# Local attention: probabilities divided by their sums ahead of their transposition, and the output built already transposed

## The edit

`exps` now also writes each row's sum to `den` (`accum_out`). VectorE divides `p` itself by that sum, in two instructions of 128x512, ahead of TensorE's transposition; the two 128x256 divisions of the result are gone. `values` swaps its operands: the values are the loaded weights and the transposed probabilities stream, so its result has head dimensions in its partitions, as the projection needs it. `turn_out` goes, ScalarE copies bank 7 to `ot` directly in the same turn as the product, and each engine's order of jobs changes as shown. The two halves of `values` stand together, ahead of `turn_qk`.

```diff
--- before.py
+++ after.py
@@ -1176,13 +1176,13 @@
     v = [arena.f32(HEADS, VW) for _ in range(R4)]
     vs = [arena.f32(HEADS, VW) for _ in range(R4)]
     negtop, rden = arena.f32(HEADS), arena.f32(HEADS)
+    den = [arena.f32(HEADS) for _ in range(2)]
     p = [arena.f32(HEADS, P) for _ in range(2)]
     pt = arena.f32(HEADS, P)
-    o = arena.f32(PAIRS, 2, DH)
     ot = arena.f32(PAIRS, P)
 
     s = {n: sem(f"l{layer}_{n}") for n in (
-        "clear zeros ht0 ht qk0 v0 sq ss clip rn t1 rot qk turned qt kt v s top e den norm pt pta o ot0 ot y "
+        "clear zeros ht0 ht qk0 v0 sq ss clip rn t1 rot qk turned qt kt v s top e den norm pt pta o ot y "
         "out").split()}
     s_h = [sem(f"l{layer}_h{r}") for r in range(R4)]
     s_x = [sem(f"l{layer}_x{r}") for r in range(R4)]
@@ -1356,33 +1356,24 @@
                 pe.wait_ge(s["qt"], after)
                 pe.wait_ge(s["kt"], after)
                 for j in range(2):
-                    pe.wait_ge(s["e"], HEADS * n + PAIRS * (j + 1))
+                    pe.wait_ge(s["norm"], 2 * n + j + 1)
                     for c in range(PAIRS):
                         last = nc.tensor.transpose(bank[3 + j][:, P * c:P * (c + 1)], p[r % 2][:, PAIRS * j + c, :], identf)
                     last.then_inc(s["pt"], 1)
 
-            def values(q, r, j):
+            def values(q, r):
                 n = R4 * q + r
-                pe.wait_ge(s["pta"], 2 * n + j + 1)
-                if j == 0:
-                    pe.wait_ge(s["v"], n + 1)
-                    pe.wait_ge(s_vs[r], 32 * (q + 1))
-                    pe.wait_ge(s["out"], n)
-                else:
-                    pe.wait_ge(s["norm"], 2 * n + 1)
+                pe.wait_ge(s["pta"], 2 * n + 2)
+                pe.wait_ge(s["v"], n + 1)
+                pe.wait_ge(s_vs[r], 32 * (q + 1))
+                pe.wait_ge(s["out"], n)
                 for c in range(PAIRS):
                     for w, rows in ((0, vs), (1, v)):
-                        last = nc.tensor.matmul(
-                            bank[7][DH * w:DH * (w + 1), VW * c:VW * c + DH + 1],
-                            pt[:, PAIRS * j + c, DH * w:DH * (w + 1)], rows[r][:, 2 * c + j, 0:DH + 1],
-                            start=True, stop=True, tile_position=(0, DH * w))
+                        for j in range(2):
+                            last = nc.tensor.matmul(
+                                bank[7][DH * j:DH * (j + 1), P * c + DH * w:P * c + DH * (w + 1)], rows[r][:, 2 * c + j, 0:DH],
+                                pt[:, PAIRS * j + c, DH * w:DH * (w + 1)], start=True, stop=True, tile_position=(0, DH * j))
                 last.then_inc(s["o"], 1)
-
-            def turn_out(q, r):
-                pe.wait_ge(s["norm"], 2 * (R4 * q + r) + 2)
-                for c in range(PAIRS):
-                    last = nc.tensor.transpose(bank[7][:, P * c:P * (c + 1)], o[:, c, :, :], identf)
-                last.then_inc(s["ot0"], 1)
 
             def project_out(q, r):
                 pe.wait_ge(s["ot"], R4 * q + r + 1)
@@ -1392,11 +1383,10 @@
                 last.then_inc(s["y"], 1)
 
             def turn(q, r):
-                for k, what, more in ((2, scores, ()), (0, turn_out, ()), (1, turn_probs, ()), (5, transpose_stream, ()),
-                                      (0, project_out, ()), (5, project_qk, ()), (1, values, (0,)), (3, turn_qk, ()),
-                                      (4, project_v, ()), (1, values, (1,))):
+                for k, what in ((2, scores), (1, turn_probs), (5, transpose_stream), (0, project_out), (5, project_qk), (1, values),
+                                (3, turn_qk), (4, project_v)):
                     if staged(q, r, k):
-                        what(*staged(q, r, k), *more)
+                        what(*staged(q, r, k))
 
             pe.wait_ge(s["clear"], CLEARED)
             turns(pe, turn)
@@ -1421,7 +1411,7 @@
                 n = R4 * q + r
                 act.wait_ge(s["v0"], n + 1)
                 if later(q):
-                    act.wait_ge(s["o"], 2 * (n - 3))
+                    act.wait_ge(s["o"], n - 3)
                     act.wait_ge(s_vs[(r + 1) % R4], 32 * (q + (r + 1) // R4))
                 nc.scalar.activation(v[r][:, :, 0:DH], bank[2].rearrange("p (h d) -> p h d", d=DH), ACT.Copy)\
                     .then_inc(s["v"], 1)
@@ -1447,24 +1437,24 @@
                 for c in range(PAIRS):
                     h = PAIRS * j + c
                     nc.scalar.activation(p[r % 2][:, h, :], bank[5 + j][:, P * c:P * (c + 1)], ACT.Exp,
-                                         bias=negtop[:, h:h + 1]).then_inc(s["e"], 1)
+                                         bias=negtop[:, h:h + 1], accum_out=den[r % 2][:, h:h + 1]).then_inc(s["e"], 1)
 
             def probs_copy(q, r, j):
                 n = R4 * q + r
                 act.wait_ge(s["pt"], 2 * n + j + 1)
-                act.wait_ge(s["o"], 2 * n)
+                act.wait_ge(s["o"], n)
                 nc.scalar.activation(pt[:, PAIRS * j:PAIRS * (j + 1), :], bank[3 + j].rearrange("p (c t) -> p c t", c=PAIRS),
                                      ACT.Copy).then_inc(s["pta"], 1)
 
             def out_copy(q, r):
                 n = R4 * q + r
-                act.wait_ge(s["ot0"], n + 1)
+                act.wait_ge(s["o"], n + 1)
                 act.wait_ge(s["y"], n)
                 nc.scalar.activation(ot, bank[7].rearrange("p (c t) -> p c t", c=PAIRS), ACT.Copy).then_inc(s["ot"], 1)
 
             def turn(q, r):
-                for k, what, more in ((0, out_copy, ()), (1, probs_copy, (0,)), (5, stream_copy, ()), (1, probs_copy, (1,)),
-                                      (2, exps, (0,)), (2, exps, (1,)), (5, squares, ()), (3, keys, ()), (3, queries, ()),
+                for k, what, more in ((1, probs_copy, (0,)), (5, stream_copy, ()), (1, probs_copy, (1,)), (2, exps, (0,)),
+                                      (2, exps, (1,)), (5, squares, ()), (1, out_copy, ()), (3, keys, ()), (3, queries, ()),
                                       (4, values_copy, ())):
                     if staged(q, r, k):
                         what(*staged(q, r, k), *more)
@@ -1512,15 +1502,12 @@
 
             def normalize(q, r, j):
                 n = R4 * q + r
-                dve.wait_ge(s["o"], 2 * n + j + 1)
-                dve.wait_ge(s["ot0"], n)
+                dve.wait_ge(s["e"], HEADS * n + PAIRS * (j + 1))
                 part = slice(PAIRS * j, PAIRS * (j + 1))
-                out = bank[7][:, 0:PAIRS * VW].rearrange("p (c d) -> p c d", d=VW)
-                nc.vector.reciprocal(rden[:, part], out[:, :, DH]).then_inc(s["den"], 1)
+                nc.vector.reciprocal(rden[:, part], den[r % 2][:, part]).then_inc(s["den"], 1)
                 dve.wait_ge(s["den"], 2 * n + j + 1)
-                nc.vector.tensor_tensor(o[:, :, j, :], out[:, :, 0:DH],
-                                        rden[:, part].unsqueeze(2).broadcast_to([P, PAIRS, DH]), ALU.mult)\
-                    .then_inc(s["norm"], 1)
+                nc.vector.tensor_tensor(p[r % 2][:, part, :], p[r % 2][:, part, :],
+                                        rden[:, part].unsqueeze(2).broadcast_to([P, PAIRS, P]), ALU.mult).then_inc(s["norm"], 1)
 
             def finish(q, r):
                 dve.wait_ge(s["y"], R4 * q + r + 1)
@@ -1529,8 +1516,8 @@
                 nc.vector.tensor_tensor(outs[r], bank[7][:, 0:D], xs[r], ALU.add).then_inc(s["out"], 1)
 
             def turn(q, r):
-                for k, what, more in ((2, maxima, (0,)), (2, maxima, (1,)), (4, norms, ()), (0, finish, ()),
-                                      (1, normalize, (0,)), (5, products, ()), (1, normalize, (1,))):
+                for k, what, more in ((1, normalize, (0,)), (1, normalize, (1,)), (2, maxima, (0,)), (2, maxima, (1,)), (4, norms, ()),
+                                      (0, finish, ()), (5, products, ())):
                     if staged(q, r, k):
                         what(*staged(q, r, k), *more)
```

## The computation

```python
# local attention, one of two layers; B=4, N=1024, 8 heads of 64, window 64
q, k = rotary_xpos(l2norm(q) * qs, l2norm(k) * ksc)
bq = q.reshape(b, h, w, WINDOW, d) * QK_SCALE
bk, bv = (look_around(bk), look_around(bv))   # the window before and the own one
sim = jnp.einsum('bhwid,bhwjd->bhwij', bq, bk)
mask = (i < j) | (i > j + WINDOW) | (j == -1)
sim = jnp.where(mask, -jnp.finfo(sim.dtype).max, sim)
attn = jax.nn.softmax(sim, axis=-1)
out = jnp.einsum('bhwij,bhwjd->bhwid', attn, bv)
o = out.reshape(b, h, n, d).transpose(0, 2, 1, 3).reshape(b, n, INNER)
x = x + o @ wo
...
```

## Where the time went without the edit

| | |
|---|---|
| median of 3 runs | 2498.03 us (2496.15 to 2499.47) |
| the profiled execution, its own time | 2496.33 us |
| its span in the trace | 2494.4 us |
| layer one's local attention, stretch read | 856 to 1115 us |
| PE, DVE, ACT, POOL busy in that stretch of 259 us | 254.11, 183.95, 187.13, 208.34 us |
| granted TensorE clock in that stretch | 1.00 |
| L1375 (values' product), first to last start | 856.0 to 1514.9 us, 2048 records |

### One profiled run, no edit

The page is one execution under the profiler, slowest core; times in us unless marked ns, Lnnn a source line. Parts: engine busy times, 40 slices in busy tenths (PEclk is TensorE's granted clock), DMA queues, the critical chain, the costliest instruction groups (busy, mean ns, idle before and its releaser), DMA issues. The chain is left out here.

```text
span 2494.4 us, 50988 instructions
## 1 busy us (share of the span) xinstructions
PE 2226.1 (89%) x19444; PEld 1005.9 (40%) x19444; DVE 1618.3 (65%) x2380; ACT 1467.3 (59%) x2939; POOL 747.9 (30%) x888
## 2 busy tenths in 40 slices
PE   4469999999999799997799996775999999999997
PEld 2212222222222477774477774443323222623224
DVE  5578889999996577755477774443675555155542
ACT  1228889999999577762277773253344444444443
POOL 2200011110000688852488881200111232022302
PEclk8759999999999899998899998988899999999998
DMA  4612311110110122212122222268211121422102
GB/s 135 179 55 57 90 27 48 26 47 26 46 41 5 36 56 57 55 45 77 43 56 57 57 53 56 72 193 227 89 49 52 36 67 56 122 61 64 39 26 68
DMA packets 202739, 165.43 MB, mean 66 GB/s; under 512 B 55495, under 2 KB 173185, under 8 KB 202369
## 3 DMA queue, kind: packets, MB, share of 16 engines
q1 hardware_dynamic: 196537, 153.91, 23.0%
q0 software_dynamic: 2048, 4.20, 0.7%
q10 hardware_dynamic: 3912, 4.07, 0.6%
HBM read 89.87 MB, written 54.53 MB: 58 GB/s over the span
## 5 line engine op out<-in xcount | busy, mean ns | idle before, releaser
L437 DVE TENSOR_REDUCE arena<-banks 128x1 f32<-128x1024 f32 x512 | 590.9, 1216 | 51.9 <-PE banks L290 51.3
L386 ACT ACTIVATE arena<-banks 128x512 f32<-128x512 f32 x1024 | 552.7, 598 | 57.5 <-PE banks L313 48.3
L799 DVE TENSOR_REDUCE arena<-banks 128x1 f32<-128x1024 f32 x256 | 312.9, 1224 | 275.6 <-PE banks L655 273.2
L775 ACT ACTIVATE arena<-banks 128x512 f32<-128x512 f32 x512 | 277.9, 594 | 357.2 <-PE banks L691 357.2
L290 PE MATMUL banks<-arena 48*128 48x512 bf16 x1024 | 327.7, 400 | 48.3 <-DMA arena<-qk 30.6
L325 PE MATMUL banks<-arena 128*32 128x256 f32 x4096 | 332.3, 397 | 13.3 <-ACT arena L402 13.3
L313 PE MATMUL banks<-arena 51*128 51x512 bf16 x1024 | 321.4, 389 | 3.0 <-DMA arena<-arena 3.0
L655 PE MATMUL banks<-arena 32*128 32x512 f32 x1024 | 294.9, 666 | 18.1 <-DMA arena<-qk 16.2
L684 PE MATMUL banks<-arena 32*128 32x512 f32 x1024 | 298.1, 643 | 0.8 <-DVE arena L2357 0.8
L701 PE MATMUL banks<-arena 128*64 128x512 f32 x1024 | 275.7, 617 | 0.0
L1279 POOL TENSOR_TENSOR arena<-arena 128x16 f32<-128x16 f32 x64 | 186.4, 2913 | 51.7 <-DVE arena L1484 50.6
(11 more groups left out here) (221 smaller groups left out, 3504.0 us busy)
## 6 DMA issues: line engine op xcount, KB each, us to landing
arena<-arena SPq DMA_DIRECT2D x128, 132.0 KB, 2.6
v<-arena SPq DMA_DIRECT2D x64, 256.0 KB, 3.4
arena<-v SPq DMA_DIRECT2D x32, 512.0 KB, 3.8
arena<-qk SPq DMA_DIRECT2D x62, 256.0 KB, 4.7
qk<-arena SPq DMA_DIRECT2D x64, 128.0 KB, 2.4
stream<-arena SPq DMA_DIRECT2D x24, 256.0 KB, 2.3
arena<-qk SPq DMA_DIRECT2D x62, 96.0 KB
arena<-in_L_attn_x SPq DMA_DIRECT2D x16, 256.0 KB, 4.0
```

The source lines that it names most:

```text
L386: nc.scalar.activation(probs[:, which % RING, :], stbank(e), ACT.Exp, scale=scale).then_inc(s_exp, 1)
L437: nc.vector.tensor_reduce(rowmax[half][:, at:at + 1], wide(k), AX.X, ALU.max).then_inc(s_jobdone, 1)
L775: nc.scalar.activation(probs[:, n % RING, :], stbank(n), ACT.Exp, scale=scale).then_inc(s_exp, 1)
L799: nc.vector.tensor_reduce(rowmax[half][:, h, t:t + 1], wide(n), AX.X, ALU.max).then_inc(s_jobdone, 1)
```

## Measured

New time over old: 1.0787, so slower.

| | before | after |
|---|---|---|
| median | 2498.41 us (2496.15 to 2499.47) | 2693.78 us (2691.61 to 2699.18) |
| ratio | | 1.0787, 95% interval 1.0768 to 1.0805 |
| span in the trace | 2494.4 us | 2697.4 us |
| first stream transposition to last residual addition, both layers | 825.2 to 1518.7 us: 693 us | 823.7 to 1719.5 us: 896 us |

The change costs 195 us. In the traces, whose spans differ by 203 us, the stretch of local attention has grown by 202 us: everything that happened lies there. (The stretch also holds layer one's feed-forward part.)

What follows compares the result with a forecast made beforehand. TensorE set the old 8.61 us turn; the division's ring would take over at 8.57 plus 1.2 us for sums, 9.77 us. 1.16 x 64 = 74 us, plus a few us, gave 2576 us, range 2508 to 2632 us.

Steps and rivals of the forecast that it cites:

- the ring: Local attention: products, division, transposition, copies, exponentials, squares, next products; 8.57 us a turn, 9.77 us with the sums.
- the row sums: `accum_out` on eight exponentials a turn: 0.15 us each assumed, 1.2 us a turn, on top of the ring.
- four transpositions: Transpositions of local attention's result, taken off TensorE: 0.49 us a turn from their start to the next job's.
- the swapped product: The values' product with swapped operands in local attention: keeps 32 records a turn, so counted as equal.
- the saving: TensorE's gain in local attention if nothing else happened: 64 x 0.49 would save 31 us.
- Two divisions of 128x512 with their reciprocals: VectorE work ahead of the probabilities' transposition: about 0.62 + 0.20 us each, so 1.64 us a turn.
- The queries and keys reach the scores later: Nothing of the values separates turned keys and queries from the scores now: a few us allowed.

Runs made afterwards that it cites:

- the kernel with the collision mended: The changed kernel, with GpSimd's 128x1024 add also waiting until both divisions of the turn have ended: 2540.7 us, ratio 1.0175 to the kernel before.

## Afterwards

### Why the prediction missed: right direction, well short of the size

The forecast was 2576 us, 78 us slower; the change made the kernel 195 us slower. The cause: VectorE's division reads two operands from SBUF, and in these traces it does not run beside GpSimd's add or multiply, which read SBUF too. It stands at the very place of the turn where GpSimd starts its 128x1024 add. The 128 divisions took 1725 ns on average instead of 704 ns, TensorE waited 144.9 us for them, and a kernel that differs only in that GpSimd's add waits for the division took 2540.7 us instead of 2693.78 us. The collision, with the clock that TensorE lost in the same kernel, is 153 of the 195 us. The direction was no luck: without the collision 43 us of the loss remain, where 78 us were forecast from the ring and the row sums.

Step by step:

- **TensorE sets the pace before, with a turn of 8.61 us; four transpositions that take 0.49 us together go, and the swapped product costs the same.** Right as a reading. As a gain it did not come whole: with sums and division left out the rest of the change took 2473.15 us against 2496.18 us, 23 us less and not 31, with a turn of 8.41 us in which TensorE waits 0.31 us for the copy of the turned queries. The swapped product was even 0.15 us a turn cheaper (1.09 us to the next job's start against 2 x 0.62 us).
- **The division closes a ring (products, division, transposition, copies, exponentials, squares, products), and this ring uses up the saving.** The ring was right, and its forecast of 8.57 us without the sums was close. With the add kept behind the division and the sums in place the turn took 9.40 us, against 9.77 us forecast, and against 8.57 + 0.74 = 9.31 us with the sums at their measured size. With the sums left out as well the turn took 8.97 us, 0.29 us of it the first division's meeting with GpSimd's multiply (0.98 us instead of 0.69 us); that kernel took 2514.02 us. Taking the divisions out of it saved 41 us, of which that meeting is about 17 us.
- **Two divisions of 128x512 with their reciprocals cost 1.64 us a turn.** This is the step that failed. The length of 692 ns came from a stage where GpSimd was busy 10 of 110 us (1610 to 1720 us), and it was carried over to a stage where GpSimd is busy 208 of 259 us. The real price was 2 x 1.725 us plus the reciprocals. The kernel before had no VectorE instruction with two large SBUF operands in this stage: its products and its old division read one operand from a bank, and they kept their 0.68 and 0.42 us beside GpSimd, as a reduction of 128x1024 out of SBUF, with one input, kept its 1.21 us. Its timeline had the clue to the place as well: the last product ended at 1016.79 and GpSimd's add began at 1017.02, just where the division was to go. These are the lines of the kernel before: its stage where the 692 ns were read (POOL busy 10.26 us), and the place in local attention.

```profile
1610.00:1720.00 110.00, 80.85 (x313) 48.61 (x314) 49.81 (x158) 53.66 (x76) 10.26 (x35) 0.84 0.71 198
```

```profile
1014.97 1.91 POOL L1283 TENSOR_TENSOR arena<-arena 128x1024 f32<-128x1024 f32 x1 [0.33 <-PE banks L1326]
...
1015.51 0.68 DVE L1502 TENSOR_TENSOR arena<-banks,arena 128x512 f32<-128x512 f32 x1
...
1016.11 0.68 DVE L1504 TENSOR_TENSOR arena<-banks,arena 128x512 f32<-128x512 f32 x1
...
1016.91 0.42 DVE L1521 TENSOR_TENSOR arena<-banks,arena 128x256 f32<-128x256 f32 x1
...
1017.02 2.37 POOL L1273 TENSOR_TENSOR arena<-arena 128x1024 f32<-128x1024 f32 x1
...
1018.84 1.21 DVE L1482 TENSOR_REDUCE arena<-arena 128x16 f32<-128x1024 f32 x1
```

- **The sums cost a small instruction each, 0.15 us, 1.2 us a turn.** The mechanism was right, the size too large: 0.093 us from exponential to exponential, so 0.74 us a turn or 48 us in all. In the changed kernel 28 us of it are paid, as in the turns with a slowed projection the sums lie beside a wait for it; put into the kernel before they cost 30 us. With the collision mended, leaving them out saved 27 us, but it also moved the first division into GpSimd's multiply, which cost about 17 us: there nearly all of it is paid.
- **The queries and keys reach the scores later.** The wait was right, and it is larger than the few us that it was given: TensorE waits 0.31 to 0.45 us a turn for the copy of the queries in the kernels with the new order. Where the ring of the division is the limit this costs nothing more; with the division gone, 0.31 us in 64 turns is 20 us, part of the saving that did not come.
- **TensorE's clock.** The prediction did not weigh it. Granted 1.00 in the stretch before, 0.91 after; a projection that followed a wait of 2.67 us spanned 2.80 us instead of 1.88 us, and ScalarE's squares waited for it, so that VectorE's next products came 6.19 us after the second division and not 5.36 us. In the kernel with the collision mended the clock was 1.00 again. The divisions' lengths account for 131 of the 153 us, which leaves 22 us; the trace of the changed kernel has 26 us of such lengthening. No run changed the clock alone.

So the account is: collision with the add and its clock 153 us, sums 27 us, the divisions out of the ring 41 us, the rest of the change minus 23 us. Each is the difference between two kernels that follow on one another, and they add up to 198 us; the direct comparison gives 195 us, as the kernel before took 2498.41 us beside one and 2496.18 us beside the other. Leaving the sums out made the first division meet the multiply, about 17 us, and that lowers the second figure and raises the third: as an estimate, the sums by themselves are 44 us and the division's own time 24 us.

The Trainium skill states the rule, in "SBUF — State Buffer", section "Who interferes with whom": a DVE instruction with two SBUF inputs contends with a GpSimd instruction that reads SBUF, and one with at most one SBUF input, outside the two-port modes, does not. The trace agrees with both halves: 1725 ns for the division out of SBUF, 0.68 us for products that read one operand from a bank. The same page, section "SBUF: two separate sides", says that the shared port pair is an exclusive lock, held for the whole instruction. The trace agrees but for a short start: a division that started 0.04 us behind the add ended 0.55 us after it, where it takes 0.69 us alone. An estimate from this case's rows: one full wait for a 2.37 us add in each of 64 turns is 152 us, where the divisions measured 131 us more than in the mended kernel.

### What to carry to other kernels

Before an elementwise instruction moves from a bank to SBUF operands, look at what GpSimd does at that point of the timeline: two SBUF inputs on VectorE mean that the two engines take turns, and a length read where GpSimd was idle does not hold where it is busy. When such a pair has to stay, the order is often free: one wait that kept GpSimd's add behind the division gave back 153 of 195 us. And what an engine's slack can take depends on where in the turn it lies: 2.3 us of idle ScalarE a turn did not hide 0.74 us of row sums, because the idle time came after the exponentials' successors had been served.

### What the runs showed of the hardware that was not expected

- VectorE with two SBUF operands and GpSimd exclude each other for all but about 0.14 us of an instruction. Both sides pay: the division went from 0.69 to as much as 2.85 us, the add from 2.34 to 2.60 us.
- `accum_out` of ScalarE is a second instruction, ACTIVATION_READ_ACCUMULATOR, with 0.19 to 0.27 us in the records. It overlaps with its neighbours, so that it adds 0.093 us (0.343 against 0.250 us) to the step between two exponentials of 128x128.
- After a wait of 2.67 us TensorE ran the next jobs at a granted clock of 0.75 and 0.66; after a wait of 2.04 us in the next turn the clock stayed at 1.00. The length of the wait alone does not decide it: elsewhere in the same trace a wait of 2.67 us was followed by 1.00 (1102 to 1105 us), and one of 2.03 us by 0.69 (969 to 972 us).
- Loading 64 columns of values and streaming 64 columns of probabilities costs a little less than the opposite did, which streamed 65 columns in two groups: 1.09 us from the start of 32 records to the next job's, against 2 x 0.62 us.
